# First stage: VectorE fills the ones, the root of chunk 1 ahead of the fills, value additions ahead of the full sums; blocks without GpSimd's drain

## The chip, the cores and the metric

The kernel runs on one core of a Trainium2 chip. The metric is the device time of one execution in microseconds. Five engines work side by side and meet only at semaphores: TensorE (PE in the profile, PEld for its weight loads), VectorE (DVE), ScalarE (ACT), GpSimd (POOL) and SyncE (SP), which issues most of the transfers. A "q" behind an engine's name stands for its queue: what is issued from it, and its semaphore instructions.

## What is computed

A layer of a language model on 4 x 2048 tokens with 256 features: a lookup of embeddings, a layer norm, an attention with compressed queries, keys and values and 16 heads, and a layer of 32 experts of which each token takes one. The part that matters here is the first one, up to the attention's inputs:

```python
h = jnp.take(weight, x, axis=0)                     # rows of the table
x = _layernorm(h)                                   # per row: mean, variance
ct_q = x @ Wd_q_w + Wd_q_b                          # latents, 128 wide
query = heads(ct_q @ Wu_q_w + Wu_q_b) + heads(_rope(ct_q @ Wq_r_w + Wq_r_b, cos, sin))
ct_kv = x @ Wd_kv_w + Wd_kv_b
key = heads(ct_kv @ Wu_k_w + Wu_k_b) + heads(_rope(x @ Wk_r_w + Wk_r_b, cos, sin))
value = heads(ct_kv @ Wu_v_w + Wu_v_b)
```

## The kernel before

The program has two blocks. The first holds three stages, one behind the other with nothing between them but semaphores: the first stage (`phase_a`: embeddings to queries, keys and values), the attention (`phase_b`) and the projection with the routing (`phase_c`). The second block (`phase_d`) holds the experts. A block ends with a barrier of all engines, before which each engine drains. The exit of a context then clears the semaphores on GpSimd (line 52) and has another barrier of all engines with drains (line 53); that stands behind both blocks.

The first stage walks over 16 chunks of 512 tokens, four per sequence (b, k), here numbered 0 to 15. The order of each engine is written out by hand, as a chain of waits and instructions. In a chunk:

- GpSimd gathers the rows of the chunk three ahead with four indirect DMAs (line 357), computes the root for the row norm of the chunk two ahead (`root`, lines 361 to 370: four small operations), the two sums of rope terms for q (lines 396 and 397) and, for q and for k, the low halves (line 405: the full sums minus ScalarE's rounded ones).
- ScalarE normalises the rows (`normalise`, line 508), copies the transposed rows (`copy_nt`, line 495) and the latents (`copy_lat`, line 500) out of PSUM and makes the high halves (`split`, line 521).
- TensorE transposes the next chunk's rows (line 421), and multiplies: latents of the next chunk (line 429), rotary parts of q and k (lines 443 and 446), contents (line 455) and values (line 460).
- VectorE makes the rope terms of q (line 558), the full sums of q (`add_content`, line 567; they wait for GpSimd's sums of q), the value additions (line 587, out of PSUM into `val`, whose rest holds ones), the row statistics of the chunk two ahead (lines 546 and 550), the rope terms of k, the sums of k (lines 598 and 599), and the full sums of k.
- SyncE stores embeddings, values and halves, in this order, and loads the next ids.

TensorE's latents of the next chunk wait for the value additions of this chunk, as both use `ps_l`. Ahead of the loop stands a start of its own on each engine: GpSimd gathers chunks 0 and 1, does the root of chunk 0, fills `val` with ones (line 380), makes the fills for the attention (`first_heads.fill`, line 381), gathers chunk 2 and does the root of chunk 1. ScalarE normalises chunk 0, copies it, normalises chunk 1 and then copies chunk 0's latents.

Of the kernel before, what the change touches and what calls it, by code (L numbers as in the profile page):

```python
# [205 lines left out]
def phase_a(nc, block, sem, dram, stage, first_heads):  # L206

    with ExitStack() as ctx:
        def sb(name, shape, dt=F32):
            return ctx.enter_context(nc.sbuf_tensor(name, shape, dt))  # L210
# [30 lines left out]
        val = sb("val", [P, 2, CT, HEADS, VW])  # L241
# [10 lines left out]
        ones_set = sem("ones_set")  # L252
# [100 lines left out]
        @block.gpsimd  # L353
        def _(pool):
            def gather(b, k):
                for t in range(CT):
                    pool.indirect_dma_start(
                        emb[:, k, t, :], None, dram["table"],
                        bass.IndirectOffsetOnAxis(ap=ids[:, k, t:t + 1], axis=0)).then_inc(rows_in[k], 16)

            def root(b, k):

                pool.wait_ge(stats_ok, after(b, k, CT))
                pool.tensor_tensor(var_eps[:, k, :], mv[:, k, :, 1], eps_sb[:], ALU.add).then_inc(eps_ok, 1)
                pool.tensor_tensor(neg_mean[:, k, :], no_mean[:], mv[:, k, :, 0], ALU.subtract).then_inc(neg_mean_ok, 1)
                pool.wait_ge(eps_ok, after(b, k))
                pool.tensor_tensor(rstd[:, k, :], var_eps[:, k, :], neg_half[:], ALU.pow).then_inc(rstd_ok, 1)
                pool.wait_ge(rstd_ok, after(b, k))
                pool.wait_ge(neg_mean_ok, after(b, k))
                pool.tensor_tensor(shift[:, k, :], neg_mean[:, k, :], rstd[:, k, :], ALU.mult).then_inc(shift_ok, 1)  # L370

            pool.memset(neg_half[:], -0.5).then_inc(half_set, 1)
            pool.memset(eps_sb[:], EPS).then_inc(half_set, 1)
            pool.memset(no_mean[:], 0.0).then_inc(half_set, 1)
            pool.wait_ge(half_set, 3)
            for k in range(2):
                pool.wait_ge(ids_in[k], 16)
                gather(0, k)
            root(0, 0)
            pool.memset(val[:], 1.0).then_inc(ones_set, 1)  # L380
            first_heads.fill(pool)
            pool.wait_ge(ids_in[2], 16)
            gather(0, 2)
            root(0, 1)

            def chunk(b, k, last):
                ahead = None if last and k + 3 >= CPB else (b, k + 3) if k + 3 < CPB else (b + 1, k + 3 - CPB)
                if ahead:

                    pool.wait_ge(norm_ok, b * (CPB * CT) + k * CT)  # L390
                    pool.wait_ge(emb_out[ahead[1]], ahead[0] * 16)
                    pool.wait_ge(ids_in[ahead[1]], ahead[0] * 16 + 16)

                pool.wait_ge(terms_ok[0], after(b, k, 4))
                pool.wait_ge(full_ok[0], b * (CPB * 2) + k * 2)
                pool.tensor_tensor(sums[:, 0, 0, :], terms[:, 0, 0, :], terms[:, 0, 1, :], ALU.subtract).then_inc(sums_ok[0], 1)
                pool.tensor_tensor(sums[:, 0, 1, :], terms[:, 0, 2, :], terms[:, 0, 3, :], ALU.add).then_inc(sums_ok[0], 1)
                if ahead:
                    gather(*ahead)
                for x in range(2):  # L400
                    if x == 1 and not (last and k + 2 >= CPB):
                        root(*((b, k + 2) if k + 2 < CPB else (b + 1, k + 2 - CPB)))

                    pool.wait_ge(high_ok[x], after(b, k))
                    pool.tensor_tensor(parts[:, k % 2, x, 1].bitcast(F32R), full[:, x], parts[:, k % 2, x, 0], ALU.subtract).then_inc(low_ok[x], 1)  # L405

            for b in range(BATCH - 1):
                for k in range(CPB):
                    chunk(b, k, False)
            for k in range(CPB):  # L410
                chunk(BATCH - 1, k, True)
# [78 lines left out]
        @block.scalar  # L490
        def _(act):
            def copy_nt(b, k):

                act.wait_ge(trans_ok, after(b, k))
                act.activation(normed_t[:, k % 2], ps_t[:], ACT.Copy).then_inc(nt_ok, 1)

            def copy_lat(b, k):
                for x in range(2):
                    act.wait_ge(lat_ps, after(b, k, 2) - (1 - x))
                    act.activation(lat[:, k % 2, x, :], ps_l[:, x, :], ACT.Identity,  # L500
                                   bias=b_cols[:, x:x + 1]).then_inc(lat_ok, 1)

            def normalise(b, k):

                act.wait_ge(shift_ok, after(b, k))
                act.wait_ge(trans_ok, b * CPB + k)
                for t in range(CT):
                    act.activation(normed[:, t, :], emb[:, k, t, :], ACT.Identity, bias=shift[:, k, t:t + 1],
                                   scale=rstd[:, k, t:t + 1]).then_inc(norm_ok, 1)

            normalise(0, 0)
            copy_nt(0, 0)
            normalise(0, 1)
            act.wait_ge(const_in, 16 * NCONST)
            copy_lat(0, 0)

            def split(b, k, x):

                act.wait_ge(full_ok[x], after(b, k, 2))
                act.wait_ge(parts_out[k % 2], uses(b, k, STORES * 16))  # L520
                act.activation(parts[:, k % 2, x, 0].bitcast(F32R), full[:, x], ACT.Copy).then_inc(high_ok[x], 1)  # L521

            def chunk(b, k, last):
                more = not (last and k == CPB - 1)
                nxt = (b, k + 1) if k + 1 < CPB else (b + 1, 0)
                if more:
                    copy_nt(*nxt)
                split(b, k, 0)
                if more:
                    copy_lat(*nxt)  # L530
                split(b, k, 1)
                if not (last and k + 2 >= CPB):
                    normalise(*((b, k + 2) if k + 2 < CPB else (b + 1, k + 2 - CPB)))

            for b in range(BATCH - 1):
                for k in range(CPB):
                    chunk(b, k, False)
            for k in range(CPB):
                chunk(BATCH - 1, k, True)

        @block.vector
        def _(dve):
            def row_stats(b, k):
                dve.wait_ge(rows_in[k], b * (16 * CT) + 16 * CT)
                for t in range(CT):
                    dve.bn_stats(stats[:, k, t, :], emb[:, k, t, :]).then_inc(stats_raw, 1)
# [14 lines left out]
            def add_content(b, k, x):  # L561
# [4 lines left out]
                for eo in range(2):  # L566
                    dve.scalar_tensor_tensor(full[:, x, eo, :], ps_r[:, 2 + eo, :], b_cols[:, 4 + 4 * x + eo:5 + 4 * x + eo],  # L567
                                             sums[:, x, eo, :], ALU.add, ALU.add).then_inc(full_ok[x], 1)

            row_stats(0, 0)  # L570
            dve.wait_ge(stats_raw, CT)
            row_moments(0, 0)
# [6 lines left out]

            def chunk(b, k, last):  # L580
                rope_terms(b, k, 0)
                add_content(b, k, 0)

                dve.wait_ge(val_out[k % 2], uses(b, k, CT * 16))
                for h in range(2):
                    dve.wait_ge(val_ps, after(b, k, 2) - (1 - h))
                    dve.tensor_tensor(val[:, k % 2, 2 * h:2 * h + 2, :, 0:HD],  # L587
                                      ps_l[:, h, :].rearrange("p (t h d) -> p t h d", t=2, d=HD),
                                      bv_twice, ALU.add).then_inc(val_ok, 1)
                ahead = None if last and k + 2 >= CPB else (b, k + 2) if k + 2 < CPB else (b + 1, k + 2 - CPB)  # L590
                if ahead:
                    row_stats(*ahead)
                    dve.wait_ge(stats_raw, after(*ahead, CT))
                rope_terms(b, k, 1)
                if ahead:
                    row_moments(*ahead)
                dve.wait_ge(terms_ok[1], after(b, k, 4))
                dve.tensor_tensor(sums[:, 1, 0, :], terms[:, 1, 0, :], terms[:, 1, 1, :], ALU.subtract).then_inc(sums_ok[1], 1)
                dve.tensor_tensor(sums[:, 1, 1, :], terms[:, 1, 2, :], terms[:, 1, 3, :], ALU.add).then_inc(sums_ok[1], 1)
                add_content(b, k, 1)  # L600
# [857 lines left out]
def phase_d(nc, dram, out, experts):  # L1458
# [9 lines left out]
    with ExitStack() as ctx:  # L1468
# [45 lines left out]
                for k in range(RING):  # L1514
                    pair(s, k, s == STEPS - 1)

        with nc.Block() as block:  # L1517
            @block.sync
            def _(sp):
                def load_rows(s, k):  # L1520
# [144 lines left out]
def build(nc, dram, out, phases="ABCD"):  # L1665
    dram["slot_rows"] = nc.dram_tensor("slot_rows", (SLOTS, ROW), F32, kind="Internal").ap()
    dram["halves"] = [nc.dram_tensor(f"halves_{x}", (BATCH * HEADS, HALVES, 2, HD // 2, SEQ), F32, kind="Internal").ap() for x in "qk"]
    with ExitStack() as experts_ctx:
        experts_sem = semaphores(nc, experts_ctx)
        with ExitStack() as whole:  # L1670
            sem = semaphores(nc, whole)
            stage, attention = FirstStage(sem), Attention(sem)
            with nc.Block() as block:
                with ExitStack() as heads_ctx:
                    first_heads = FirstHeads(nc, heads_ctx, sem)
                    phase_a(nc, block, sem, dram, stage, first_heads)
# [69 lines left out]
```

## Time and profile before

| | us |
|---|---|
| median of 3 runs (3351.03 to 3359.83) | 3354.92 |
| the profiled execution | 3353.22 |
| its span, first to last instruction | 3351.2 |
| TensorE busy | 3220.0 (96%) |
| VectorE busy | 2888.2 (86%) |
| ScalarE busy | 2468.3 (74%) |
| GpSimd busy | 572.2 (17%) |

All times of the trace count from the span's start. The timeline lists instructions by their start; a row's first number is the start, the second how long it (or a run of xN of them) took, and in brackets stands how long the engine was idle before it and what it waited for. "issue" there is time for which the profile shows no waker. The ends of matmuls are modelled. The engine's busy share is an average over stages with different limits, so the stage that is changed is read by itself.

### The profile page before, as it was taken

How to read it: one execution, taken by the hardware profiler on the slowest of the kernel's cores; microseconds unless marked ns; L12 is line 12 of the kernel's file. 1: busy time of each engine (PE TensorE's matmuls, PEld its weight loads, DVE VectorE, ACT ScalarE, POOL GpSimd, SP SyncE). 2: the span in 40 equal slices, each digit the busy share in tenths (PEclk: the TensorE clock that was granted, in tenths of full speed). 3: DMA queues.
4: the chain of work that ended last, by engine and by line, in shares of the span. 5: the costliest groups of instructions: out<-in, count | busy, mean ns of one | idle time of the engine just before them, and what ended most of it. 6: DMA issues, size and time to landing. Idle time of an engine off the chain costs nothing. (4 is left out here: it accounts for less than half of the span.)

```text
span 3351.2 us, 67576 instructions
## 1 busy us (share of the span) xinstructions
PE 3220.0 (96%) x27520; PEld 1381.0 (41%) x27520; DVE 2888.2 (86%) x3156; ACT 2468.3 (74%) x4578; POOL 572.2 (17%) x753
## 2 busy tenths in 40 slices
PE   7997999999999999999999999999999999986998
PEld 3443333333333333333333333333333333375665
DVE  5778999999999999999999999999999999375232
ACT  3431788888888888888888888888888888832221
POOL 7882000000000000000000000000000000065233
PEclk9997899999999999999999999999999999987999
DMA  6895222131313131313131222212222220078662
GB/s 197 243 296 160 45 61 57 55 69 39 71 37 71 37 74 37 74 37 71 40 84 38 71 46 62 51 58 51 60 48 58 45 83 21 30 260 275 213 221 97
DMA packets 250466, 305.40 MB, mean 91 GB/s; under 512 B 45013, under 2 KB 177662, under 8 KB 244780
## 3 DMA queue, kind: packets, MB, share of 16 engines
q1 hardware_dynamic: 238124, 271.63, 29.1%
q0 software_dynamic: 12032, 29.45, 2.7%
q8 instruction: 217, 3.56, 0.5%
q14 instruction: 93, 0.76, 0.1%
HBM read 165.81 MB, written 139.23 MB: 91 GB/s over the span
## 5 line engine op out<-in xcount | busy, mean ns | idle before, releaser
L1016 DVE TENSOR_REDUCE max_parts<-ps_m 128x2 f32<-128x1024 f32 x2048 | 2486.9, 1224 | 82.9 <-PE ps_m L866 75.3
L1001 ACT ACTIVATE probs<-ps_s 128x512 f32<-128x512 f32 x4096 | 2217.0, 597 | 308.6 <-PE ps_s L897 115.1
L866 PE MATMUL ps_m<-keys,queries 48*128 48x512 f32 x4096 | 1484.9, 453 | 18.7 <-DVE max_parts L1016 18.7
L897 PE MATMUL ps_s<-queries,keys 51*128 51x512 f32 x4096 | 1479.1, 446 | 12.6 <-DMA queries<-neg_rows 3.4
L914 PE MATMUL ps_o<-probs,vals 128*32 128x256 f32 x16384 | 1295.5, 391 | 0.0
L897 PEld LDWEIGHTS ps_s<-queries,keys 51*128 51x128 f32 x4096 | 610.0, 185 | 837.0 <-issue 790.2
L866 PEld LDWEIGHTS ps_m<-keys,queries 48*128 48x128 f32 x4096 | 596.7, 187 | 78.1 <-DVE max_parts L1016 51.6
L914 PEld LDWEIGHTS ps_o<-probs,vals 128*32 128x32 f32 x16384 | 329.4, 108 | 719.0 <-issue 697.6
L822 POOL TENSOR_TENSOR heads_out<-weighted,recip_rows 128x512 f32<-128x512 f32 x63 | 80.8, 1283 | 2145.3 <-DMA recip_rows<-recip_rows_dram 2145.3
L1646 DVE TENSOR_TENSOR hidden<-ps_u,silu 128x320 f32<-128x320 f32 x64 | 31.5, 492 | 136.4 <-PE ps_u L1578 136.4
L1622 ACT ACTIVATE silu<-ps_g 128x320 f32<-128x320 f32 x64 | 28.0, 438 | 147.6 <-PE ps_g L1578 147.6
L1551 POOL DMA_INDIRECT out<-result,tokens_d x80 | 77.8, 972 | 182.5 <-DVE result L1652 163.3
L567 DVE SCALAR_TENSOR_TENSOR full<-ps_r,b_cols,sums 128x512 f32<-128x512 f32 x64 | 45.1, 747 | 62.2 <-issue 57.2
L521 ACT ACTIVATE parts<-full 128x1024 fp32r<-128x1024 f32 x32 | 33.8, 1057 | 83.9 <-DVE full L567 67.4
L1652 DVE SCALAR_TENSOR_TENSOR result<-ps_y,rows_d 128x256 f32<-128x256 f32 x80 | 38.7, 484 | 54.7 <-PE ps_y L1589 54.7
L405 POOL TENSOR_TENSOR parts<-full,parts 128x1024 fp32r<-128x1024 f32 x32 | 75.6, 2363 | 39.5 <-ACT parts L521 39.2
L1578 PE MATMUL ps_g<-rows_td,w_gate 128*128 128x320 f32 x256 | 77.7, 448 | 0.5 <-issue 0.5
L429 PE MATMUL ps_l<-normed_t,w_down_qkv 128*128 128x512 f32 x128 | 64.0, 646 | 14.3 <-DVE val L587 13.1
L1321 ACT ACTIVATE rows_c<-resid,shift_c,rstd_c 128x256 f32<-128x256 f32 x64 | 33.2, 589 | 57.6 <-POOL shift_c L1216 57.6
L1578 PE MATMUL ps_u<-rows_td,w_up 128*128 128x320 f32 x256 | 74.1, 432 | 0.0
L1254 PE MATMUL ps_p<-w_o,att_t 128*128 128x256 f32 x256 | 71.6, 443 | 2.5 <-DVE resid L1349 2.5
L1589 PE MATMUL ps_y<-w_down,hidden 128*64 128x256 f32 x640 | 72.6, 382 | 0.7 <-DVE hidden L1646 0.7
(108 smaller groups left out, 1563.8 us busy)
## 6 DMA issues: line engine op xcount, KB each, us to landing
slot_rows<-empty SPq DMA_DIRECT2D x16, 1290.0 KB, 5.2
rows_d<-slot_rows SPq DMA_DIRECT2D x16, 1290.0 KB, 8.5
vext<-val SPq DMA_DIRECT2D x64, 256.0 KB, 4.9
halves_q<-parts SPq DMA_DIRECT2D x64, 256.0 KB, 3.7
halves_k<-parts SPq DMA_DIRECT2D x64, 256.0 KB, 3.1
keys<-halves_k SPq DMA_DIRECT2D x32, 512.0 KB, 7.9
queries<-halves_q SPq DMA_DIRECT2D x128, 128.0 KB, 3.3
vals<-vext SPq DMA_DIRECT2D x32, 512.0 KB, 5.6
```

The source lines that it names most:

```text
L405: pool.tensor_tensor(parts[:, k % 2, x, 1].bitcast(F32R), full[:, x], parts[:, k % 2, x, 0], ALU.subtract).then_inc(low_ok[x], 1)
L429: last = pe.matmul(ps_l[:, x, :], w_down[:, x, d, :], normed_t[:, k % 2, d, :], start=d == 0, stop=d == KD - 1)
L822: pool.tensor_tensor(heads_out[:, lu % 2, :], weighted[:, lu % 2, :], recip_rows[:, lu % 2, :], ALU.mult).then_inc(heads_ok, 1)
L866: mm = pe.matmul(ps_m[m % 2][:, h, :], queries_r[par][rows, qt, p, t * P:(t + 1) * P], keys_r[par][rows, p, c * 512:(c + 1) * 512], start= ...
L897: pe.matmul(ps_s[bank][:], keys_r[par][rows, p, k * P:(k + 1) * P], queries_r[par][rows, qt, p, :], start=True, stop=True).then_inc(scores ...
L914: mm = pe.matmul(ps_o[32 * j:32 * j + 32, cols], vals[:, par, k, VW * j:VW * (j + 1)], probs[:, (n + j) % RING, cols], start=k == 0 and ha ...
L1001: act.activation(probs[:, n % RING, :], ps_s[bank][:], ACT.Exp, scale=SCALE).then_inc(probs_ok[bank], 1)
L1016: dve.tensor_reduce(max_parts[:, lu % 2, :, p, t, c], ps_m[m % 2][:], AX.X, ALU.max).then_inc(maxima_ok[m % 2], 1)
L1254: mm = pe.matmul(ps_p[:, t // 2, t % 2 * DM:(t % 2 + 1) * DM], att_t[:, k, d, t * P:(t + 1) * P], w_o[:, d, :], start=d == 0, stop=d == KD ...
L1551: pool.indirect_dma_start(out, bass.IndirectOffsetOnAxis(ap=tokens[:, k, i:i + 1], axis=0), result[:, k % 2, i, :], None, bounds_check=T - ...
L1578: mm = pe.matmul(bank[m][:, 0:CAP], w[:, k, KD * e + d, m * P:(m + 1) * P], by_half[:, :, e, :], start=d == 0, stop=d == KD - 1)
L1589: mm = pe.matmul(ps_y[n % 2][e * HALF:(e + 1) * HALF, 0:DM], hidden[:, k % 2, e, f, i * HALF:(i + 1) * HALF], w_down[:, k, (FF // P) * e + ...
```

## The change

Five edits in the first stage and one in the blocks:

1. GpSimd no longer fills `val` with ones; VectorE does, as its first instruction.
2. GpSimd does the root of chunk 1 right behind that of chunk 0, then gathers chunk 2, and makes the attention's fills last.
3. ScalarE copies chunk 0's latents ahead of its normalisation of chunk 1.
4. VectorE's value additions stand ahead of the full sums of q, in every chunk.
```diff
@@ -377,11 +377,10 @@
             root(0, 0)
-            pool.memset(val[:], 1.0).then_inc(ones_set, 1)
-            first_heads.fill(pool)
+            root(0, 1)
             pool.wait_ge(ids_in[2], 16)
             gather(0, 2)
-            root(0, 1)
+            first_heads.fill(pool)
@@ -510,9 +509,9 @@
             normalise(0, 0)
             copy_nt(0, 0)
-            normalise(0, 1)
             act.wait_ge(const_in, 16 * NCONST)
             copy_lat(0, 0)
+            normalise(0, 1)
@@ -567,6 +566,7 @@
+            dve.memset(val[:], 1.0).then_inc(ones_set, 1)
             row_stats(0, 0)
@@ -579,7 +579,6 @@
             def chunk(b, k, last):
                 rope_terms(b, k, 0)
-                add_content(b, k, 0)
 
                 dve.wait_ge(val_out[k % 2], uses(b, k, CT * 16))
                 for h in range(2):
@@ -587,6 +586,7 @@
                                       bv_twice, ALU.add).then_inc(val_ok, 1)
+                add_content(b, k, 0)
@@ -1514,7 +1514,7 @@
-        with nc.Block() as block:
+        with nc.Block(no_gpsimd_drain=True) as block:
@@ -1670,7 +1670,7 @@
-            with nc.Block() as block:
+            with nc.Block(no_gpsimd_drain=True) as block:
```

## Rows read from the trace of the kernel before

**Rows 1.** Timeline, chunk 3 of the first stage: start, us, engine, line, operation, tiles

```profile
84.97 1.28 POOL L396 TENSOR_TENSOR sums<-terms 128x512 f32<-128x512 f32 x1
...
87.56 1.41 DVE L567 SCALAR_TENSOR_TENSOR full<-ps_r,b_cols,sums 128x512 f32<-128x512 f32 x2 [3.40 <-issue]
...
88.89 1.28 DVE L587 TENSOR_TENSOR val<-ps_l,b_v 128x512 f32<-128x512 f32 x2
...
92.44 2.37 POOL L405 TENSOR_TENSOR parts<-full,parts 128x1024 fp32r<-128x1024 f32 x1
...
94.44 0.92 DVE L598 TENSOR_TENSOR sums<-terms 128x512 f32<-128x512 f32 x1
...
95.47 1.88 PE L443 MATMUL ps_r<-lat,w_qr 128*128 128x512 f32 x4
...
96.06 1.41 DVE L567 SCALAR_TENSOR_TENSOR full<-ps_r,b_cols,sums 128x512 f32<-128x512 f32 x2
...
98.63 2.37 POOL L405 TENSOR_TENSOR parts<-full,parts 128x1024 fp32r<-128x1024 f32 x1 [1.32 <-ACT parts L521]
...
100.95 1.28 POOL L396 TENSOR_TENSOR sums<-terms 128x512 f32<-128x512 f32 x1
```

**Rows 2.** Timeline, chunks 13 and 14, which gather nothing

```profile
256.29 2.35 POOL L405 TENSOR_TENSOR parts<-full,parts 128x1024 fp32r<-128x1024 f32 x1 [2.67 <-ACT parts L521]
256.38 3.70 PE L429 MATMUL ps_l<-normed_t,w_down_qkv 128*128 128x512 f32 x8 [0.66 <-DVE val L587]
...
260.60 0.66 DVE L598 TENSOR_TENSOR sums<-terms 128x512 f32<-128x512 f32 x1
...
277.55 1.41 DVE L567 SCALAR_TENSOR_TENSOR full<-ps_r,b_cols,sums 128x512 f32<-128x512 f32 x2 [1.55 <-PE ps_r L455]
```

**Rows 3.** Timeline, chunk 8

```profile
169.11 1.26 POOL L396 TENSOR_TENSOR sums<-terms 128x512 f32<-128x512 f32 x1 [3.85 <-DMA emb_rows<-emb]
...
174.34 6.22 PE L429 MATMUL ps_l<-normed_t,w_down_qkv 128*128 128x512 f32 x8 [4.54 <-DVE val L587]
...
182.32 1.41 DVE L567 SCALAR_TENSOR_TENSOR full<-ps_r,b_cols,sums 128x512 f32<-128x512 f32 x2 [2.25 <-PE ps_r L455]
```

**Rows 4.** Timeline, the start of the first stage

```profile
12.03 1.40 DVE L546 BATCH_NORM_STATS2 stats<-emb 128x6 f32<-128x256 f32 x4 [12.03 <-DMA emb<-in_table,ids]
...
20.91 6.12 PE L429 MATMUL ps_l<-normed_t,w_down_qkv 128*128 128x512 f32 x8 [1.21 <-ACT normed_t L495]
...
25.31 0.34 PEld L429 LDWEIGHTS ps_l<-normed_t,w_down_qkv 128*128 128x128 f32 x1 [0.52 <-issue]
...
26.01 0.19 PEld L429 LDWEIGHTS ps_l<-normed_t,w_down_qkv 128*128 128x128 f32 x1 [0.36 <-issue]
...
26.70 2.07 ACT L508 ACTIVATE normed<-emb,shift,rstd 128x256 f32<-128x256 f32 x4 [5.94 <-POOL shift L370]
...
30.07 3.75 PE L443 MATMUL ps_r<-lat,w_qr 128*128 128x512 f32 x4 [3.04 <-ACT lat L500]
...
34.06 0.75 DVE L558 SCALAR_TENSOR_TENSOR terms<-ps_r,b_cols,cos_sb 128x512 f32<-128x512 f32 x1 [11.88 <-PE ps_r L443]
```

**Rows 5.** Busy time by stretch: five engines, then the granted clock

```profile
28.00:30.00 2.00, 0.00 (x0) 0.00 (x0) 0.00 (x0) 1.92 (x4) 0.00 (x0) 0.82 0.00 0
```

**Rows 6.** Blocks' ends, lines 1673, 1517, 52, 53: ns min/median/max, first and last start

```profile
L1673 POOLq DRAIN  x1: 9748/9748/9748, 3079.6 to 3079.6; - x1
L1673 SPq DRAIN  x1: 7/7/7, 3086.1 to 3086.1; - x1
...
L1517 POOLq DRAIN  x1: 9517/9517/9517, 3340.5 to 3340.5; - x1
L1517 SPq DRAIN  x1: 7/7/7, 3345.0 to 3345.0; - x1
...
L52 POOLq DRAIN  x4: 70/96/230, 3089.6 to 3350.7; - x4
...
L53 POOLq DRAIN  x3: 34/34/40, 3090.9 to 3350.9; - x3
```

## The prediction, made before the changed kernel was run

> **What bounds the kernel now.** I read the page first: the attention stage fills most of the span with VectorE and TensorE nearly always busy, and the change touches nothing there, so only two places count: the first stage (16 chunks, here numbered 0 to 15) and the ends of the two blocks. Then I read the timeline of one steady chunk of the first stage on all engines [rows 1], looking for the wait that ends last. The eye falls on VectorE: its full sums of q wait 3.40 us for GpSimd's sums, and the value additions (1.28 us for the pair) come behind them. It looks as if 1.20 us a chunk (start to start: a pair takes 1.28 with its tail) could be hidden in that wait. But the cycle that sets the period must be followed through all engines. From row to row: GpSimd's sums at 84.97; its low halves of q at 92.44, behind four gather issues, ending at 94.81; VectorE's full sums of k at 96.06; GpSimd's low halves of k at 98.63, after ScalarE's high halves; sums again at 100.95. That is 15.98 us, the period. GpSimd stands idle in it for 1.32 us only, and the value additions are not in it.
>
> VectorE meets that cycle at one point: its own sums of k (L598), two SBUF inputs, start at 94.44, 0.37 us before GpSimd's low halves (also SBUF inputs) end, and take 0.92 us. Where no GpSimd operation of that kind runs beside it, the same instruction takes 0.66 [rows 2]. So the overlap of 0.37 cost 0.26, and the instruction ended 0.55 after GpSimd's. VectorE is held there; it arrives early already.
>
> **Value additions ahead of the full sums: 12 of 13 chunks win nothing.** With them in the 3.40 us wait, VectorE reaches its sums of k 1.20 us earlier, so 1.57 instead of 0.37 before the low halves end. If it is held until they end, the sums end at 94.81 + 0.55 as before, the full sums of k start at 96.06 as before, and the period stays 15.98. That is my value: 0 in the chunks that issue a gather (0 to 12), but for chunk 8, below. The other reading of the row is that VectorE gets a part of its speed: of 0.37 us, 0.11 was used, 30%. Then of 1.57 us, 0.47 would be used, the sums would end 0.19 after GpSimd instead of 0.55, and 13 x 0.36 = 4.7 us would be won. I take both as the bounds, 0 to 4.7, and 0 as the value, since VectorE's end follows GpSimd's by the same 0.55. The Trainium skill, SBUF — State Buffer, section "Who interferes with whom", says that a VectorE instruction with two SBUF inputs and a GpSimd instruction that reads SBUF exclude one another for the whole instruction, whichever starts second waiting. By that rule this part of the change wins 0 in these chunks, by the 30% reading 4.7; the row agrees with the rule as far as an overlap of 0.37 us can show it.
>
> What waits behind the moved additions: VectorE now waits for the values' matmuls before the full sums. They are due within the 3.40 us, since TensorE runs them right behind the content matmuls; cost 0 while that wait lasts. ScalarE's high halves and GpSimd's low halves of q follow the full sums, which don't move, as GpSimd's sums still release them. SyncE's value stores are released earlier and stay in their place.
>
> Chunk 8 is different. Its sums of q came late, held by a store of embeddings [rows 3]. TensorE then waited 4.54 us for the value additions, lost its clock (8 matmuls in 6.22 us instead of 3.70 [rows 2, 3]) and held VectorE's full sums of k by 2.25. With the additions ahead, TensorE goes straight on, and the full sums of k come by GpSimd's cycle: sums at 169.11, + 9.84 to the end of the low halves, + 1.25 = 180.20 instead of 182.32: **2.1 us** (bounds 0, if another clock loss takes its place, and 2.25).
>
> Chunks 13 to 15 gather nothing, so GpSimd's low halves of q start at 256.29, right behind ScalarE, and end before VectorE's sums (260.60): nobody holds VectorE, and the 1.20 counts [rows 2]. In chunk 13 TensorE is next: its latent matmuls waited 0.66 for the additions, and with what it waits for the full sums I allow 1.05. In chunk 14 the full sums waited 1.55 for TensorE; it runs on without the wait, 2.0 in all. In chunk 15 the earlier VectorE meets the low halves again: 0.4 more. Sum **2.4 us**, bounds 0 and 3 x 1.20 = 3.6.
>
> **The start.** ScalarE's second normalisation (26.70, 2.07 us) waited 5.94 us for GpSimd's root of chunk 1 and stands ahead of the latents' copies, though the latent matmuls ended at 20.91 + 6.12 = 27.03 [rows 4]. From 28.77 the two copies and their wait took until 30.07, 0.65 each. With the copies first, one is done while the matmuls still run and the last one follows them; the rotary matmuls start at 27.03 + 0.65 + some 0.2, at 27.9: 2.16 earlier. Then the clock: the latents' weight loads fell from 0.34 (25.31) to 0.19 us (26.01), so the clock had risen to 2.4 GHz, and the slice 28 to 30 has a mean of 0.82 [rows 4, 5], 64% of it at full and the rest at half: it fell at 29.3, in the idle time that the change fills. From 27.9 the four rotary matmuls should then take 1.88 as in the steady chunk [rows 1] instead of 3.75. The first rope terms start at about 29.8 instead of 34.06: **4.2 us**; 2.1 if the clock falls all the same. Everything later in the stage follows.
>
> The rest of the start is hidden. The root of chunk 1 runs ahead of its memsets and of the gather of chunk 2, but the copies no longer wait for it, so that brings nothing. The gather's four issues (4.88 us, 87.56 to 92.44 in rows 1) now end behind the root, some 2 us after the 26.70 at which both were done; VectorE reads these rows behind the first full sums, at about 36.7, so 8 us remain for them to land; beyond that cover each us would count. GpSimd's fills come last and must end by its first sums, near 32.8: some 4 us, and without the large one they are short. VectorE's fill of the ones has no row; 4096 columns are 8 times a 512-column instruction of 0.66, 5.3 us from the start on, and VectorE's first rows land at 12.03 [rows 4]: 0, and at worst 1.7 us, if it held GpSimd's first gather issues as the sums of k are held.
>
> **Blocks without the drain.** At the seam SyncE is done at 3086.1 and GpSimd's drain ends at 3079.6 + 9.75 = 3089.35; at the end 3345.0 and 3340.5 + 9.52 = 3350.02 [rows 6]. All wait at the barrier for the later one, so the drains cost 3.2 and 5.0 us. Behind the barrier GpSimd has a reset drain (at most 0.23) and another plain drain (0.034 to 0.040), unchanged. These rows stand behind a long drain and can't tell what they take alone: the bounds are 0 (the later ones take over the whole wait) and 8.2 us. I take **8.0**, the long wait gone and 0.2 for the reset.
>
> **Sum.** 4.2 + 2.1 + 2.4 + 8.0 = 16.7 us. The profiled execution took 3353.22 (span 3351.2 and 2.0 around it), so 3336.5; the median of the runs is 1.7 above that execution, so I write 3338.
>
> **Rivals.** (1) The drain is paid by the next one, so that this part doesn't do what it says: 3338 + 8 = 3346. For it: the wait is for something that GpSimd has outstanding, and a plain drain follows. Against: a reset stands between, and the next drains took under 0.24 us. (2) The port doesn't hold VectorE: the additions' 1.20 counts in each of chunks 0 to 12, 13 x 1.20 = 15.6, so 3322. For it: the 3.40 us wait. Against: 0.92 against 0.66. (3) Slower: the value additions, now beside GpSimd's low halves of k and its sums, exclude them as VectorE's sums do. Two additions of 0.6 between GpSimd's two sums move the full sums by 1.20 in each of 16 chunks, + 19.2: 3357; with (1) 3365. It decides from 1.04 us a chunk (16.7 / 16). Against: the additions have one input in PSUM; so have the full sums, which take 1.41 the pair in the steady chunk, beside GpSimd's work, and in chunk 14 alike [rows 1, 2].
>
> **How the numbers follow.** The forecast has 0.53, (1) 0.25, (2) 0.12, (3) 0.05, the rest (smaller gains at the start, a clock lost elsewhere) 0.05. The range takes the bounds: down by 4.7 and the spread of runs of about 4, up by 8 and by the clock or gather at the start and chunk 8, some 4: 3329 to 3350. It leaves out (2) and (3). Faster by over 0.3% (about what a measurement of this kernel can tell) means below 3344.9: the forecast and (2), and a part of (1), which lies at the edge: 0.68; same 0.28; slower 0.04.
>
> **What would show it.** The period from GpSimd's sums to its next sums: 15.98 still (14.8 by (2), over 17 by (3)); VectorE's first sums of k at about 2.1 us instead of 0.92, ending 0.55 behind the low halves; the first rope terms at 29.8 (31.9 without the clock); no wait of TensorE for value additions in chunk 8; the blocks' barrier right behind SyncE, and short drains in the reset. Wrong would be a long drain there, or sums of k that stay short.

## The result, and the profile after

| | before | after |
|---|---|---|
| median, us | 3352.72 (6 runs, 3347.80 to 3359.83) | 3337.73 (6 runs, 3334.21 to 3340.24) |
| ratio, 95% interval | | 0.9952 (0.9940 to 0.9965) |
| profiled execution, us | 3353.22 | 3340.24 |
| its span, us | 3351.2 | 3338.3 |
| VectorE busy, us | 2888.2 | 2908.5 |
| GpSimd busy, us | 572.2 | 568.8 |

The medians differ by 15.0 us (0.45%), and the ratio of 0.9952 is 16.1 us, by its interval 11.7 to 20.1. 16.7 us were forecast, and the median stands 0.3 us from the forecast's 3338. VectorE got busier by 20 us while the kernel got faster: that is where the reading starts.

A steady chunk (3) in the timeline of the changed kernel; the same rows of before are [rows 1]:

```profile
79.91 1.49 DVE L586 TENSOR_TENSOR val<-ps_l,b_v 128x512 f32<-128x512 f32 x2 [0.38 <-PE ps_l L459]
...
80.39 1.28 POOL L395 TENSOR_TENSOR sums<-terms 128x512 f32<-128x512 f32 x1
...
82.99 1.41 DVE L566 SCALAR_TENSOR_TENSOR full<-ps_r,b_cols,sums 128x512 f32<-128x512 f32 x2 [1.60 <-POOL sums L396]
...
87.87 2.35 POOL L404 TENSOR_TENSOR parts<-full,parts 128x1024 fp32r<-128x1024 f32 x1
...
88.67 2.10 DVE L598 TENSOR_TENSOR sums<-terms 128x512 f32<-128x512 f32 x1
...
90.17 0.66 POOL L364 TENSOR_TENSOR var_eps<-mv,eps_sb 128x4 f32<-128x4 f32 x1
...
91.47 1.41 DVE L566 SCALAR_TENSOR_TENSOR full<-ps_r,b_cols,sums 128x512 f32<-128x512 f32 x2
...
94.05 2.37 POOL L404 TENSOR_TENSOR parts<-full,parts 128x1024 fp32r<-128x1024 f32 x1 [1.33 <-ACT parts L520]
...
96.38 1.27 POOL L395 TENSOR_TENSOR sums<-terms 128x512 f32<-128x512 f32 x1
```

The value additions stand in the wait for GpSimd's sums, which has shrunk from 3.40 to 1.60 us, and the period is still 15.99 us (80.39 to 96.38). VectorE comes to its sums of k 1.55 us before the low halves of q end (87.87 + 2.35 = 90.22), and the first sum takes 2.10 us instead of 0.92, ending at 90.77: 0.55 behind the low halves, as before. What was saved ahead of the sums is waited away in them. The other chunks of this profile say the same: the overlap is 0.15 us in chunk 14, 0.52 in chunk 9, 0.87 in chunk 15, 1.19 in chunk 10 and 1.47 to 1.56 in the others (chunk 13 has none), and the sum ends 0.55 or 0.56 us behind the low halves every time.

The start of the stage, as [rows 4]:

```profile
1.66 3.47 DVE L569 MEMSET val<- 128x4096 f32 x1 [1.66 <-PEq L1742]
...
12.03 1.40 DVE L545 BATCH_NORM_STATS2 stats<-emb 128x6 f32<-128x256 f32 x4 [6.90 <-DMA emb<-in_table,ids]
...
20.91 5.58 PE L428 MATMUL ps_l<-normed_t,w_down_qkv 128*128 128x512 f32 x8 [1.20 <-ACT normed_t L494]
...
27.11 2.06 ACT L507 ACTIVATE normed<-emb,shift,rstd 128x256 f32<-128x256 f32 x4
27.36 1.96 PE L442 MATMUL ps_r<-lat,w_qr 128*128 128x512 f32 x4 [0.87 <-ACT lat L499]
...
29.56 0.75 DVE L557 SCALAR_TENSOR_TENSOR terms<-ps_r,b_cols,cos_sb 128x512 f32<-128x512 f32 x1 [8.18 <-PE ps_r L442]
```

VectorE's fill ends at 5.13, long before the first rows (12.03, where they stood before). The normalisation of chunk 1 now runs beside the rotary matmuls, which start at 27.36 instead of 30.07 and take 1.96 us instead of 3.75. The first rope terms are 4.50 us earlier.

Chunk 8, as [rows 3], and in the second fence the stretches behind it (busy time of five engines, granted clock):

```profile
164.60 1.26 POOL L395 TENSOR_TENSOR sums<-terms 128x512 f32<-128x512 f32 x1 [4.27 <-DMA emb_rows<-emb]
164.70 3.60 PE L428 MATMUL ps_l<-normed_t,w_down_qkv 128*128 128x512 f32 x8
167.18 1.41 DVE L566 SCALAR_TENSOR_TENSOR full<-ps_r,b_cols,sums 128x512 f32<-128x512 f32 x2 [5.90 <-POOL sums L396]
...
172.72 1.98 PE L442 MATMUL ps_r<-lat,w_qr 128*128 128x512 f32 x4 [2.09 <-DVE terms L557]
...
172.86 2.10 DVE L598 TENSOR_TENSOR sums<-terms 128x512 f32<-128x512 f32 x1
...
175.66 1.41 DVE L566 SCALAR_TENSOR_TENSOR full<-ps_r,b_cols,sums 128x512 f32<-128x512 f32 x2
...
177.12 2.60 PE L454 MATMUL ps_r<-lat,w_uq 128*128 128x512 f32 x4 [2.42 <-DVE full L566]
```

```profile
178.00:180.00 2.00, 2.00 (x5) 0.93 (x4) 1.70 (x3) 2.00 (x5) 1.77 (x1) 0.59 1.15 352
180.00:182.00 2.00, 2.00 (x7) 1.62 (x6) 0.47 (x1) 0.12 (x1) 2.00 (x3) 0.56 1.07 382
```

TensorE's latents go on without the 4.54 us wait and at full clock, and the full sums of k don't wait for TensorE. But the store of embeddings holds GpSimd 4.27 us instead of 3.85, and the clock is lost all the same, at 178.4 us instead of 172.6 (0.59 and 0.56 in the two stretches), behind two waits of TensorE for VectorE, of 2.09 and 2.42 us. That loss doesn't move the next sums of q, which come 15.95 us behind these.

Chunk 13 and the end of the stage, as [rows 2]; the last row is the attention's first maximum:

```profile
250.02 2.35 POOL L404 TENSOR_TENSOR parts<-full,parts 128x1024 fp32r<-128x1024 f32 x1 [2.67 <-ACT parts L520]
...
253.13 0.66 DVE L598 TENSOR_TENSOR sums<-terms 128x512 f32<-128x512 f32 x1
...
254.62 1.41 DVE L566 SCALAR_TENSOR_TENSOR full<-ps_r,b_cols,sums 128x512 f32<-128x512 f32 x2 [0.23 <-PE ps_r L454]
...
284.42 15.92 DVE L1016 TENSOR_REDUCE max_parts<-ps_m 128x2 f32<-128x1024 f32 x14
```

Here no low halves meet the sums: 0.66 us, and the period falls to 14.68.

The blocks' ends, as [rows 6]:

```profile
L1673 SPq DRAIN  x1: 7/7/7, 3081.4 to 3081.4; - x1
...
L1517 SPq DRAIN  x1: 7/7/7, 3337.1 to 3337.1; - x1
...
L52 POOLq DRAIN  x4: 65/90/225, 3081.7 to 3337.9; - x4
...
L53 POOLq DRAIN  x3: 40/40/40, 3083.0 to 3338.1; - x3
```

The drains of 9.75 and 9.52 us are gone, and the later ones take what they took before (at most 0.23 and 0.04 us): they don't pay for the one left out. The blocks still end behind GpSimd's last transfers, as SyncE waits for their landing (lines 1204 and 1541 of the changed kernel) ahead of its own drain.

### The profile page after: what moved, and what is told of

Its sections match the earlier page's. It is cut to its first block and busy times, and to the rows that moved or that the text cites. A ratio compares the mean times of both kernels' runs of the same rounds, so it can differ in the third digit from the quotient of the medians.

```text
span 3338.3 us, 67582 instructions
## 1 busy us (share of the span) xinstructions
PE 3216.4 (96%) x27520; PEld 1382.3 (41%) x27520; DVE 2908.5 (87%) x3157; ACT 2467.4 (74%) x4578; POOL 568.8 (17%) x752
## 5 line engine op out<-in xcount | busy, mean ns | idle before, releaser
L866 PE MATMUL ps_m<-keys,queries 48*128 48x512 f32 x4096 | 1489.1, 454 | 18.2 <-DVE max_parts L1016 18.2
L1239 POOL DMA_INDIRECT slot_rows<-rows_c,slot x64 | 63.4, 991 | 20.8 <-issue 15.4
```

The lines of the kernel that those rows point to most:

```text
L866: mm = pe.matmul(ps_m[m % 2][:, h, :], queries_r[par][rows, qt, p, t * P:(t + 1) * P], keys_r[par][rows, p, c * 512:(c + 1) * 512], start= ...
L1239: pool.indirect_dma_start(dram["slot_rows"], bass.IndirectOffsetOnAxis(ap=slot[:, k, t:t + 1], axis=0), rows[:, k, t, :], None, bounds_che ...
```

## The experiments

The change is four edits in the first stage and one in the blocks; three of the five are run alone here, the other two are taken out together. The lengths of the stretches between fixed marks, from the timeline of one execution of each kernel (us): the first rope terms; GpSimd's sums of q from chunk 0 to 7, 7 to 9 and 9 to 13; from there to the first max reduce; from there to GpSimd's last issue of line 1239 (the routing's end); from that to the load of the identity in the second block (the seam); from GpSimd's last issue to the end of the span. Kernels with "order", "act" or "drain" in their names have one edit alone and stand twice, from two executions.

| kernel | terms | 0 to 7 | 7 to 9 | 9 to 13 | to max | attention, routing | seam | end | us |
|---|---|---|---|---|---|---|---|---|---|
| before | 34.06 | 112.20 | 37.97 | 63.92 | 42.00 | 2788.98 | 9.08 | 8.78 | 3353.22 |
| only_order | 33.26 | 112.14 | 37.02 | 63.93 | 39.54 | 2792.74 | 9.08 | 8.76 | 3353.30 |
| time_order | 32.51 | 112.29 | 36.66 | 64.25 | 39.56 | 2788.97 | 9.08 | 8.71 | 3347.81 |
| only_act | 28.89 | 112.23 | 37.92 | 63.91 | 42.01 | 2789.15 | 9.08 | 8.75 | 3347.81 |
| time_act | 29.18 | 112.29 | 37.65 | 63.93 | 42.00 | 2789.22 | 9.09 | 8.80 | 3348.01 |
| only_drain | 33.58 | 112.21 | 36.42 | 63.92 | 42.00 | 2795.24 | 6.01 | 3.77 | 3348.90 |
| time_drain | 31.62 | 112.17 | 36.84 | 63.92 | 42.02 | 2795.11 | 5.77 | 3.82 | 3347.07 |
| no_pool | 29.87 | 112.25 | 37.22 | 64.33 | 39.57 | 2789.13 | 5.80 | 3.81 | 3337.85 |
| after | 29.56 | 111.76 | 36.25 | 64.30 | 39.57 | 2793.12 | 5.76 | 3.76 | 3340.24 |
| after_again | 30.38 | 111.84 | 35.98 | 63.97 | 39.57 | 2791.92 | 5.55 | 3.77 | 3338.81 |
| before_psum | 32.17 | 109.97 | 37.87 | 62.85 | 42.01 | 2793.16 | 9.08 | 8.77 | 3351.57 |
| after_psum | 29.03 | 102.65 | 33.94 | 58.69 | 39.54 | 2791.92 | 5.94 | 3.75 | 3322.21 |
| after_split | 29.82 | 102.66 | 34.80 | 58.89 | 39.55 | 2789.59 | 5.62 | 3.76 | 3320.76 |

### One edit alone

**The value additions ahead alone.**

```diff
                 rope_terms(b, k, 0)
-                add_content(b, k, 0)
...
                                       bv_twice, ALU.add).then_inc(val_ok, 1)
+                add_content(b, k, 0)
```

> The kernel before with the value additions ahead of the full sums of q, and nothing else of the change. Theory (VectorE's sums of k are held until GpSimd's low halves of q end, so what VectorE saves ahead of them is waited away): in chunks 0 to 12 the period stays 15.98 us and the first sum of k grows from 0.92 to about 2.1 us; chunk 8 gives about 1.8 us and chunks 13 to 15 about 2.4, so that the first max reduce starts at about 293.1 - 4.2 = 288.9 us and the whole is about 4 us shorter than before. Rival (a mere slowing by overlap): period about 15.6, first max reduce near 284. Rival (order alone does nothing, the end of the stage was won by other parts): 293.

Timeline of chunk 3 (low halves of q, first sum of k):

```profile
91.61 2.36 POOL L405 TENSOR_TENSOR parts<-full,parts 128x1024 fp32r<-128x1024 f32 x1
...
92.41 2.12 DVE L598 TENSOR_TENSOR sums<-terms 128x512 f32<-128x512 f32 x1
```

The sum takes 2.12 us, the period is 15.98, and the first max reduce starts at 288.87. The first stage is as the theory has it, but the whole took 3353.30 against 3353.04 for before: 4.5 us more than in before's profile went by behind the first max reduce (3062.5 against 3058.1). Over more runs:

> The kernel with the value additions ahead alone, timed in several rounds. In the first look its whole time was that of before (3353.3 against 3353.04), though its first max reduce came 4.3 us earlier. Theory (chunks 13 to 15 give 2.4 us, chunk 8 some 1 to 2, and the stretch behind the first max reduce varies by up to 8 us from run to run whatever the kernel): the median is 2.5 to 4.5 us below that of before, ratio 0.9987 to 0.9993. Rival (the attention takes the gain back, as a rule): ratio 1.000.

3352.14 (12 runs) against 3354.70 (29 runs), ratio 0.9997 (0.9987 to 1.0008). The medians differ by 2.6 us, but the interval holds 0 and the theory's 4 us alike: this edit can be read from the stretches, not from the whole.

**ScalarE's copy ahead alone.**

```diff
             copy_nt(0, 0)
-            normalise(0, 1)
             act.wait_ge(const_in, 16 * NCONST)
             copy_lat(0, 0)
+            normalise(0, 1)
```

> The kernel before with ScalarE's copy of the latents ahead of the normalising of chunk 1, and nothing else. Theory: the first rope terms move from 34.06 to about 29.6 us, and the steady period hands those 4.5 us on unchanged: chunk 8's first sums of q 4.5 earlier, first max reduce at about 288.6 us. If the clock falls in the start as the matmuls bunch, terms at about 31.9 and 290.9. Rival (GpSimd's fills, still behind the first root, and the ones that it sets keep the start where it was, and the move of those to VectorE was what won it): terms at 33 to 34.

Terms at 28.89 without GpSimd's edits, first max reduce at 287.94; the rival falls. Over more runs:

> The kernel with ScalarE's copy of the latents ahead alone, timed in several rounds. Theory (the first rope terms' 4 us are handed on through the whole stage): the median is 3.5 to 4.5 us below that of before, ratio about 0.9988; rope terms at 29 to 30.4 us again. Rival (the store of embeddings that chunk 8 waits for doesn't move with the stage and takes it back): ratio 1.000, and chunk 8's sums of q at 168 to 169 us.

Terms at 29.18; 3352.83 (11 runs) against 3354.70, ratio 1.000 (0.9987 to 1.0013). Chunk 8's sums came at 163.88 and at 164.37, so the store moved with the stage, and the gain is there at the first max reduce (288.03). In the whole it isn't shown: the medians differ by 1.9 us where 3.5 to 4.5 were expected, and the interval holds 0 and 4 us alike, so the rival isn't excluded by it.

**The blocks without the drain alone.**

```diff
-        with nc.Block() as block:
+        with nc.Block(no_gpsimd_drain=True) as block:
...
-            with nc.Block() as block:
+            with nc.Block(no_gpsimd_drain=True) as block:
```

> The kernel before with both blocks ended without GpSimd's drain, and nothing else. Theory: first stage as before (first max reduce at 293 us); at the seam the load of the identity follows GpSimd's last DMA issue after about 5.8 us instead of 9.1, and at the end the span ends 3.8 us after that queue's last issue instead of 8.8: 8.3 us in all, with the drains that come after (lines 52 and 53) under 0.25 us each. Rival (the next drain pays for the one left out): a drain of GpSimd of 3 to 5 us at line 52, and 0 to 3 us won.

The seam fell from 9.08 to 6.01 us and the end from 8.78 to 3.77: 8.1 us, at the two places where it was expected. The whole fell by 4.1 us only, as the attention and the routing took 6.3 us more in this execution than in before's profile. Over more runs:

> The kernel with the blocks without GpSimd's drain alone, timed in several rounds. Theory (3.3 us at the seam and 5.0 at the end, on every run): the median is 8.0 to 8.6 us below that of before, ratio 0.9974 to 0.9976. Rival (what the drain waited for is paid elsewhere, as the first look's 4.1 us could mean): 4 us, ratio 0.9988.

3347.87 (11 runs) against 3354.70, ratio 0.9977 (0.9968 to 0.9986), that is 4.7 to 10.7 us; seam and end gave 3.31 and 4.96. The medians differ by 6.8 us, less than the 8.0 to 8.6 expected, which the interval holds; the rival's 0.9988 lies just outside of it. So most of the 8.3 us is kept. Attention and routing took 2795.1 us again, 6.1 more than in before's profile, and whether a part of the gain is lost there is open (more on that below). Of the parts this one alone shows in the whole.

**Without GpSimd's edits and VectorE's fill.** The changed kernel with these lines as they were:

```diff
             root(0, 0)
-            root(0, 1)
+            pool.memset(val[:], 1.0).then_inc(ones_set, 1)
+            first_heads.fill(pool)
             pool.wait_ge(ids_in[2], 16)
             gather(0, 2)
-            first_heads.fill(pool)
+            root(0, 1)
...
-            dve.memset(val[:], 1.0).then_inc(ones_set, 1)
```

> The changed kernel without its edits on GpSimd and the fill of the ones: the fill of ones stays on GpSimd, the second root behind the gather and the fills; ScalarE's copy ahead, the value additions ahead and the blocks without the drain are in. Theory (those edits lie beside other work): rope terms at about 29 us, first max reduce at 284 to 285 us, whole within 3 us of the changed kernel (3335 to 3341). Rival (the root of chunk 1 ahead of the fills sets chunk 1's start): normalising of chunk 1 waits for the root, the second rope terms and all after are 1 to 4 us later.

The whole is the changed kernel's (one execution of 3337.85 against the median of 3337.73), terms stand at 29.87, and chunk 1's sums of q come 15.99 us behind chunk 0's, where the changed kernel has 15.90: the rival's 1 to 4 us aren't there. The first max reduce came at 286.22, 1.2 us later than expected, for the most part by chunk 8 (21.27 us from chunk 7's sums to its own, against 20.30 and 20.01 in the changed kernel).

Chunks 0 to 7 took 112.25 us, as in the other kernels with the old fills and the sums of k from SBUF (112.14 to 112.29), against 111.76 and 111.84 with the new ones: 0.4 us, where I had 0. Some 0.08 of it lies behind chunk 0. The rest is a step of 16.34 to 16.37 us instead of 15.97 to 16.00 between chunks 5 and 6, in which VectorE stands idle ahead of the full sums of k while the profile shows no waker; in the kernel before:

```profile
128.38 1.41 DVE L567 SCALAR_TENSOR_TENSOR full<-ps_r,b_cols,sums 128x512 f32<-128x512 f32 x2 [0.46 <-issue]
```

The place of GpSimd's fills alone doesn't make this step: the run `before_psum` below has the old fills and not the step (15.71 there as elsewhere). Why it comes is open.

### What holds the sums of k

**The same sums with one input from PSUM.** The work per element stays, but the sums are of other values, so that the kernel no longer computes the layer.

```diff
+                more = not (last and k == CPB - 1)
+                if more:
+                    dve.wait_ge(nt_ok, after(b, k) + 1)
-                dve.tensor_tensor(sums[:, 1, 0, :], terms[:, 1, 0, :], terms[:, 1, 1, :], ALU.subtract).then_inc(sums_ok[1], 1)
-                dve.tensor_tensor(sums[:, 1, 1, :], terms[:, 1, 2, :], terms[:, 1, 3, :], ALU.add).then_inc(sums_ok[1], 1)
+                dve.tensor_tensor(sums[:, 1, 0, :], ps_t[:, 0, :] if more else terms[:, 1, 0, :], terms[:, 1, 1, :], ALU.subtract).then_inc(sums_ok[1], 1)
+                dve.tensor_tensor(sums[:, 1, 1, :], ps_t[:, 1, :] if more else terms[:, 1, 2, :], terms[:, 1, 3, :], ALU.add).then_inc(sums_ok[1], 1)
```

> The changed kernel with the first input of VectorE's two sums of k taken from PSUM (the transposed rows) instead of SBUF, in all chunks but the last; the sums are then of other values, all else is computed as before on them. The work per element is the same. Theory (a VectorE operation with two SBUF inputs can't begin beside GpSimd's operation, one with a PSUM input can): the first sum of k takes about 0.7 us instead of 2.1 and VectorE's cycle loses 1.4 us; the period falls from 15.99 to 14.6 to 14.8 us, until TensorE's own sum binds, and the first max reduce starts 15 to 18 us earlier, at 267 to 270 us instead of 284.4. Rival (the sums wait for a semaphore or for the rope terms' writes, not for a port): they stay at 2.1 us, 284.

Timeline of chunk 3:

```profile
83.48 2.37 POOL L404 TENSOR_TENSOR parts<-full,parts 128x1024 fp32r<-128x1024 f32 x1
...
84.26 0.66 DVE L601 TENSOR_TENSOR sums<-ps_t,terms 128x512 f32<-128x512 f32 x1
...
84.84 0.68 DVE L602 TENSOR_TENSOR sums<-ps_t,terms 128x512 f32<-128x512 f32 x1
...
85.79 0.21 POOL L364 TENSOR_TENSOR var_eps<-mv,eps_sb 128x4 f32<-128x4 f32 x1
```

The sum runs in full beside the low halves and takes 0.66 us. The period falls to 14.67, the first max reduce comes at 266.84 and the one execution takes 3322.21 us, the time that the rival without a hold had (3322). So it is the second SBUF input beside GpSimd's operation that held the sums; the next but one kernel shows it without touching the arithmetic.

The same edit on the kernel before:

> The kernel before with the first input of VectorE's two sums of k taken from PSUM (the transposed rows) instead of SBUF, in all chunks but the last; the sums are then of other values, all else is computed as before on them. Theory: in the old order the value additions keep VectorE so long that only 0.25 us of the sum (0.92 us) is the hold, so the period falls by 0.25 to 0.35 us only, to about 15.7, and the first max reduce starts 3 to 4 us earlier. The value additions' order is then worth what lies between this run and the changed kernel with the same edit: about 1 us a chunk. Rival (the sums' operands matter for another reason than the low halves): a gain per chunk as large as in the changed kernel, 1.3 us, period 14.7.

Period 15.71: 0.27 less than before, what the overlap of 0.37 us had cost; first max reduce 5.3 us earlier, 1.9 of them from a faster start. From this kernel to the one above only the change's own edits differ, and chunks 0 to 7 fall from 109.97 to 102.65: 7.3 us, and neither kernel has the long step between chunks 5 and 6. The value additions' order is worth 1.0 us a chunk as soon as nothing holds the sums, and nothing with the hold.

**Two of the four gather issues behind the low halves of q.** This leaves the arithmetic alone and moves the low halves instead:

```diff
-            def gather(b, k):
-                for t in range(CT):
+            def gather(b, k, first=0, past=CT):
+                for t in range(first, past):
...
-                    gather(*ahead)
+                    gather(*ahead, 0, CT // 2)
                 for x in range(2):
+                    if x == 1 and ahead:
+                        gather(*ahead, CT // 2, CT)
```

> The changed kernel with two of GpSimd's four gather issues of a chunk moved behind the low halves of q (ahead of the next root), so that the low halves of q end before VectorE comes to its sums of k and the sums meet gather issues instead. Nothing is left out. Theory (it is the low halves' overlap that holds the sums, and a gather issue holds nothing): the first sum of k takes about 0.7 us instead of 2.1, the low halves of q end about 2.5 us earlier, and the period falls from 15.99 to 14.7 to 14.9 us, where low halves of k, behind ScalarE's high halves, bind the next sums of q; first max reduce at 267 to 271 us, whole about 3321 to 3325. Rival (a gather issue holds VectorE's two-input operation as well): sums stay near 2 us, no gain. Second rival (the later gathers bring the rows too late for the next but one chunk's statistics): a wait for emb ahead of the statistics, and less than half of the gain.

Timeline of chunk 3, and busy time of one period (TensorE is the first column behind the length) in this kernel and in the changed one:

```profile
81.96 2.35 POOL L406 TENSOR_TENSOR parts<-full,parts 128x1024 fp32r<-128x1024 f32 x1 [0.24 <-ACT parts L522]
...
84.46 0.97 POOL L357 DMA_INDIRECT emb<-in_table,ids  x1
...
85.06 0.66 DVE L600 TENSOR_TENSOR sums<-terms 128x512 f32<-128x512 f32 x1
...
85.64 0.69 DVE L601 TENSOR_TENSOR sums<-terms 128x512 f32<-128x512 f32 x1
...
85.73 1.41 POOL L357 DMA_INDIRECT emb<-in_table,ids  x1 [0.30 <-issue]
```

```profile
76.77:91.45 14.68, 14.68 (x46) 7.59 (x45) 12.42 (x25) 6.48 (x9) 13.10 (x13) 1.00 0.90 284
```

```profile
80.39:96.38 15.99, 14.89 (x46) 7.60 (x45) 13.79 (x25) 6.48 (x9) 13.48 (x14) 1.00 0.85 264
```

The low halves end at 84.31, the sums meet gather issues and take 0.66 us, and TensorE has no idle time left in the chunk. This kernel took 3322.21 (4 runs, 3315.97 to 3325.18) against 3351.72 (7 runs) for before, ratio 0.9912 (0.9896 to 0.9929): with the same arithmetic it is 29.5 us faster than before, where the change won 15.0. Behind the start no statistics waited for gathered rows, so the second rival falls too.

### How far one execution carries

> The changed kernel once more, for a second profile: how much of what lies between the first max reduce and the seam repeats. Theory (the moment at which TensorE's clock comes back in the attention's first pass isn't tied to the work, and the rest of the attention repeats): first max reduce within 1 us of 284.4, the stretch from there to the first product of heads, 117.5 us in the first profile, may differ by up to 4 us, the drains at both ends within 0.1 us of before. Rival (the attention gives back what the first stage won, as a rule of the work): the stretch and the attention repeat within 0.5 us.

The changed kernel again: first max reduce at 284.73, the seam and the end as before. The stretch from the first max reduce to the first product of heads (line 822) took 120.97 us instead of 117.48. The granted clock in stretches of 5 us, in the first profile and in this one:

```profile
345.00:350.00 5.00, 5.00 (x52) 1.71 (x45) 4.53 (x4) 3.77 (x8) 0.00 (x0) 0.94 0.00 0
```

```profile
345.00:350.00 5.00, 5.00 (x32) 1.47 (x31) 3.13 (x3) 2.81 (x6) 0.00 (x0) 0.50 0.00 0
350.00:355.00 5.00, 5.00 (x32) 1.70 (x28) 2.98 (x3) 2.18 (x5) 0.00 (x0) 0.57 0.00 0
```

In these rows TensorE is busy throughout, and until the clock comes back it runs at half of it (1.2 GHz), as in every stretch since the first stage's end; from 284.0 to 345.6 us together it was busy for 43.1 of 61.6 us in the first profile. The clock came back at 345.6 in the one (0.94 is 0.6 us at half and 4.4 at full) and at 354.3 in the other: 61 and 70 us behind the first max reduce, with the same instructions. In only_drain and time_drain it was 70 too, in before 60, in only_order 65. This isn't the whole spread: attention and routing together differ by 6.3 us over the table (2788.97 to 2795.24), with no line of the change in them. What makes the rest wasn't tried.

## Why the prediction came out

Two sums can be made. From the two profiles: 4.50 (terms) + 0.44 (chunks 0 to 7) + 1.72 (7 to 9) - 0.38 (9 to 13) + 2.43 (to the first maximum) + 3.32 (seam) + 5.02 (end) = 17.05 us, of which attention and routing took back 4.1: before's profile had one of the shortest of all, and no line of the change is in them. The seven kernels without the drain took 2792.3 there in the mean and the six with it 2790.4, but the groups overlap (2789.13 to 2795.24 and 2788.97 to 2793.16), so that a link is neither shown nor excluded. From the means of the table, each edit's stretch over all kernels that have it against all that don't (chunks 0 to 13 without the three psum and split kernels): 3.33 + 0.42 + 0.73 - 0.24 + 2.45 + 3.30 + 4.98 = 14.97, and the medians differ by 14.99; that the two meet so closely is luck, as attention and routing are left out and the interval is 11.7 to 20.1. By the prediction's steps:

- **Value additions in chunks 0 to 12, 0 us: held.** Period 15.98 and 15.99. The end of the sums 0.55 behind the low halves, at an overlap of 0.37 [rows 1] and of 1.55 alike, excludes the 30% reading, and the run with a PSUM input shows that the second SBUF input is what counts. The rule of the Trainium skill, SBUF — State Buffer, section "Who interferes with whom", by which the two exclude one another for the whole instruction, would give 1.55 + 0.66 = 2.21 us, an estimate; the 2.10 measured agree with it within 0.11.
- **Chunk 8, 2.1 us: mis-sized.** 1.72 between the two profiles, 0.73 in the mean (7 to 9: 37.36 in five executions with the old order, 36.63 in five with the new; the groups overlap, 36.42 to 37.97 and 35.98 to 37.22). TensorE's wait went, as the prediction said: chunk 8 to 9 takes 15.94 to 15.97 with the new order, 17.1 to 18.2 with the old, and the 18.10 of before's profile was near the top. What failed is that the sums of chunk 8 were left at their place: they follow the landing of the store, and chunk 7 to 8 takes 20.0 to 21.3 with the new order against 19.3 to 20.3. SyncE issues that store 5.1 to 5.2 us behind chunk 7's sums in all of them, next after four loads of keys and one of ids; it landed 14.0 to 15.0 us after its issue with the old order and 14.7 to 16.0 with the new, where the median store of the stage takes 5.2 to 5.4. Whether the order makes it land later isn't shown: in after_psum, with the new order, it took 14.2. Nor was it tried whether the loads ahead of it hold it.
- **Chunks 13 to 15, 2.4 us: held**, 42.0 against 39.56, and chunk by chunk: 1.06, 0.93 and 0.45 us, where I had 1.05, about 1.0 and 0.4.
- **The start, 4.2 us: the right steps, one of them mis-sized.** The rotary matmuls start 2.39 us earlier in the mean (27.34 in seven executions with the copy ahead, 29.73 in six without), where I had 2.16. The other half was the clock: I took the 3.75 us of [rows 4] for what they always take. Over the six executions without the copy ahead they took 3.75, 3.65, 3.36, 2.70, 1.96 and 1.95, with it 1.95 or 1.96 in all seven. The idle 2.4 to 3.8 us ahead of them cost clock in four of the six executions only, so the part is worth 0.94 in their mean and not 1.87.
- **Roots, gather, fills and the ones, 0 us: nearly.** The ones took 3.47 us against an estimated 5.3, and GpSimd's first gather issue beside them took 1.13 us in both kernels, so nothing was held. The gather's 4.88 us were read from VectorE's row at 87.56; its first issue is at 87.61, so 4.83, which changes nothing. The 0.4 us of chunks 0 to 7 were unforeseen, and most of them are VectorE's idle time between chunks 5 and 6, whose cause is open.
- **The drains, 8.0 us: held**, 8.3 (3.30 + 4.98). The 0.2 that I had kept for the reset isn't paid again.

The rivals: (1) falls with the short drains at lines 52 and 53; (3) falls with the period, and the additions took 1.49 a pair instead of 1.28 [rows 1]. (2) is false for this kernel, but its price was about right for the kernels in which nothing holds the sums: a period of 14.67, where it had 14.8. The median within 0.3 us owes something to chance: chunk 8 and the start were set 2.2 us too high, chunks 0 to 7 and the drains 0.7 too low, and the forecast started from a median of 3354.92 for before. From the 3352.72 of six runs the same sum gives 3336.0.

## What to carry to other kernels

A wait that one sees on an engine is room for other work only if the engine isn't held again before it meets the cycle: look whose end each of its later instructions follows, and by how much. Where a VectorE operation with two SBUF inputs overlaps a GpSimd operation that reads SBUF, as the low halves do here, look first whether one of them can be moved or an input taken from PSUM; as long as the overlap stood, reordering ahead of it won nothing here. A clock loss that one profile shows may be a matter of chance: ask how often it comes before putting its full price into a sum, and compare stretches between fixed marks over several executions where the whole varies by more than the edit is worth.

## What the runs showed of the hardware beside that

- GpSimd's operations grow beside the sums too. Its small `var_eps` (128x4) takes 0.66 us beside VectorE's held sum (90.17 in the steady chunk of after), and 0.21 in the run with PSUM inputs. In the kernel with the split gather the issue beside the second sum took 1.40 or 1.41 us in the steady chunks, where the one ahead of it took 0.96 or 0.97, while the sums kept their 0.66 and 0.69.
- VectorE's fill of 128x4096 fp32 took 3.47 us, 0.85 ns a column, against 1.29 for a 512-column operation with two inputs (0.66 us).
- A GpSimd queue that had a drain of 9.5 to 9.7 us at the block's end showed none over 0.23 us when that one was left out, though GpSimd's last issues had begun only some 4.2 and 3.4 us earlier (3077.54 and 3334.54; the reset's drains stand from 3081.7 to 3337.9).
